# Layer 0's one-hot picks take the row of numbers from free PSUM columns, and its sums lie 131 columns apart

## The chip, the cores and the metric

One Trainium2 chip, one of its cores. The metric is the device time of one execution in microseconds (us); of a kernel run several times it is the median. The engines of the core are TensorE (PE in the profile, its weight loads PEld), VectorE (DVE), ScalarE (ACT), GpSimd (POOL) and SyncE (SP).

## What is computed

A graph network of two layers on 50,000 nodes and 50,000 edges, 128 features each, all in float32. The edges are sorted by their receiver `dst`; the senders `src` are random.

```python
h = relu(layernorm(x))
transf = h @ W_node + b_node
msgs = norm * relu(transf[src] + edge_attr @ W_edge + b_edge)      # norm from the degrees of src and dst
agg = segment_sum(msgs, dst) + relu(transf + root) / degree(dst)
x = x + relu(agg)                                                  # layer 0
h = relu(layernorm(x))
agg = segment_sum((h * n)[src], dst) * n                           # n = max(degree(dst), 1) ** -0.5
out = concat([h, agg]) @ weight + bias
x = x + out / norm(out)                                            # layer 1
```

## The kernel before

The rows are cut into 98 groups of 4 tiles (T = 4) of 128 rows; nodes and edges are cut alike. The kernel has a first part (counts of the senders, layernorm and the table of node rows, written to memory, up to about 305 us), then layer 0 (about 305 to 864 us) and layer 1 (to the end). Each engine has its own instruction stream, written out by hand as one "step" for each group, with stages of several groups interleaved in a step (`grp(i, u, lag)` gives the group that a stage handles, `lag` steps behind the newest). Semaphores order the engines.

Layer 0, for each group:
- GpSimd issues four indirect DMAs (`gather`, line 613): 128 rows each of the node table by the column of indices `src_use` in SBUF, into `gath`, a ring of 8 groups. Its stream in layer 0 holds nothing else. It may run 7 groups ahead of the messages and waits for the gather of four groups before.
- TensorE multiplies the edges by `we` (L1064), adds the gathered rows through a product with the identity (L1137); ScalarE turns the bank into messages in a ring in SBUF (L1296), 128 features and 3 more columns each (WM = 131).
- VectorE makes the picks (line 866): a one-hot matrix of 128x128 for each tile and each of two (for 13 "wide" groups: three) message tiles that can hold its receivers. A pick instruction compares the row of numbers 0 to 127, `iota`, with the positions `rel`, for four tiles at once: 512 output elements per partition, both inputs in SBUF and both read with steps of zero.
- TensorE sums the messages by `sums` (L1108), 8 products of 131 columns per message tile, into one of two pairs of PSUM banks: banks 2 and 3 for even groups, 6 and 7 for odd ones. Tile j's sums start at column 256 j of the pair, so each bank holds two tiles.
- VectorE takes the 3 extra columns of all four tiles from the pair (`scales`, L899, one instruction), joins the sums with `q` into `v` (L918, four instructions), adds `xb` (L932, `x1`, 512 elements, two inputs in SBUF), and takes the statistics (L941, then L903, L913, L924, L926, L936). ScalarE makes `q` from the scales (L1274) and the normalised `h` (L1306), both are stored.

VectorE's step in its order is: scales (L899), aggregates of the group before (L903), picks for the group two ahead (L866; they wait for the sums of the group two before them, which used the same buffer), reciprocal (L913), `v` (L918), L924 and L926, `x1` (L932), L936, statistics (L941). The sums of a group wait for its picks, the messages of three groups on, and the `v` of the group two before.

Layer 1 makes its picks by the same function, with its gathers (POOL L613, `ring<-table`) beside them; its sums go to banks 4 and 5, four tiles of 128 columns in a bank. Among its VectorE instructions are L954 (a tensor_tensor of 512 elements, one input in PSUM, one in SBUF), L983 (a tensor_scalar of 512 elements from PSUM), and L996 (four scalar_tensor_tensors of 128 elements, two inputs in SBUF).

```python
def pair(par):
    return banks[:, (2, 6)[par]:(2, 6)[par] + 2, :].rearrange("p b f -> p (b f)")
```

Of the kernel before, what the change touches and what calls it, by code (L numbers as in the profile page):

```python
# [12 lines left out]
P = 128  # L13
D = 128
NODES = 50000
T = 4
# [16 lines left out]
WM = D + COLS  # L33
# [3 lines left out]
def gnn_kernel(nc: bass.Bass, x, edgeT, srcT, dstT, dst_cur, dst_next, dst_first, group_tile_in, tile_no_in,  # L37
# [3 lines left out]
    ALU = mybir.AluOpType  # L41
# [18 lines left out]
    with ctx:  # L60
# [15 lines left out]
        iota = sb("iota", [P, TILES + 4])  # L76
# [16 lines left out]
        count = sb("count", [P, 2, HIGH + 1], f16)  # L93
# [6 lines left out]
        scales = sb("scales", [P, TILES, COLS])  # L100
# [191 lines left out]
            return nc.tensor.matmul(out[:, 0:size], low_hot[:, g % 4, :, j], high_hot[:, g % 4, j, 0:size],  # L292
                                    start=first, stop=last, skip_group_check=True)

        def pair(par):

            return banks[:, (2, 6)[par]:(2, 6)[par] + 2, :].rearrange("p b f -> p (b f)")

        def scale_of(which, n, j):

# [383 lines left out]
        def _(dve):  # L684
# [168 lines left out]
            ins.then_inc(S["rel_used"], 1)  # L853
            dve.wait_ge(S["rel_used"], 1)
            dve.wait_ge(S["tables_rdy"], 2)

            def third_of(n):

# [1 line left out]

            rel_flat = rel[:, :, :, :].rearrange("p g w j -> p (g w j)")

            def picks(n, third, par, ready):

                def some(first, size):
                    return V.tensor_tensor(  # L866
                        pick[:, par, first:first + size, :],
                        iota[:, 0:P].unsqueeze(1).to_broadcast([P, size, P]),
                        rel_flat[:, bass.ds(n * (SPAN * T) + first, size)].unsqueeze(2).to_broadcast([P, size, P]),
                        ALU.is_equal)  # L870

                some(0, T)
                with dve.If(third > 0):
                    some(2 * T, T)
                some(T, T).then_inc(ready, 1)
# [10 lines left out]
            def layer0_step(i, u):  # L886
                last = grp(i, u, LAG + 2)
                if last:
                    m, mslot, mr = last
                    at = bass.ds(m * T, T)  # L890

                    dve.wait_ge(S["l_bn"], m + 1)
                now = grp(i, u, LAG + 1)
                if now:
                    n, slot, r = now

                    dve.wait_ge(S["seg_done"], n + 1)
                    found = pair(slot % 2).rearrange("p (j f) -> p j f", j=T)[:, :, D:WM]
                    V.tensor_scalar(scales[:, bass.ds(n * T, T), :], found, 1.0, None,  # L899
                                    ALU.add).then_inc(S["l_scale"], 1)  # L900
                if last:
                    for j in range(T):
                        ins = V.bn_aggr(mv[:, mslot, j, :], bnst[:, mslot % 2, j, :])  # L903
                    ins.then_inc(S["l_stats"], 1)
                p = grp(i, u, LAG - 1)
                if p:
                    third = third_of(p[0])

                    need(dve, S["seg_done"], p[0] - 1)
                    picks(p[0], third, p[1] % 2, S["pick_rdy"])  # L910
                if last:
                    dve.wait_ge(S["l_sd"], m + 1)
                    V.reciprocal(rstd1[:, at], sd[:, mslot, :]).then_inc(S["l_rs"], 1)  # L913
                if now:
                    dve.wait_ge(S["q_rdy"], n + 1)
                    dve.wait_ge(S["l_scale"], n + 1)
                    for j in range(T):
                        ins = V.scalar_tensor_tensor(v[:, j, :], pair(slot % 2)[:, j * 256:j * 256 + D],  # L918
                                                     scale_of(1, n, j), q[:, slot % 2, j, :],
                                                     ALU.mult, ALU.add)  # L920
                    ins.then_inc(S["v_rdy"], 1)
                if last:
                    dve.wait_ge(S["l_rs"], m + 1)
                    V.scalar_tensor_tensor(nb1[:, at], mv[:, mslot, :, 0], -1.0, rstd1[:, at],  # L924
                                           ALU.mult, ALU.mult).then_inc(S["l_nb"], 1)
                    V.tensor_tensor(sc1[:, mslot, :], rstd1[:, at], scales[:, at, 2], ALU.mult)  # L926
                if now:
                    dve.wait_ge(S["v_rdy"], n + 1)

                    dve.wait_ge(S[f"xl_in{slot}"], 16 * (r + 1))  # L930
                    need(dve, S[f"x1_out{slot}"], 16 * r)
                    V.scalar_tensor_tensor(x1[:, slot, :, :], v[:, :, :], 0.0, xb[:, slot, :, :],  # L932
                                           ALU.max, ALU.add).then_inc(S["x1_rdy"], 1)
                if last:
                    dve.wait_ge(S["l_nb"], m + 1)
                    V.tensor_tensor(bi1[:, mslot, :], nb1[:, at], scales[:, at, 2], ALU.mult).then_inc(  # L936
                        S["l_coef"], 1)
                if now:
                    dve.wait_ge(S["x1_rdy"], n + 1)
                    for j in range(T):  # L940
                        ins = V.bn_stats(bnst[:, slot % 2, j, :], x1[:, slot, j, :])  # L941
                    ins.then_inc(S["l_bn"], 1)
# [4 lines left out]
            def layer1_step(i, u):  # L947
# [11 lines left out]
                if n:  # L959
                    n, slot, r = n  # L960
                    third = third_of(n)

                    need(dve, S["o_seg"], n - 1)
                    picks(n, third, slot % 2, S["o_pick"])
                n = grp(i, u, 2)
                if n:
                    n, slot, r = n
# [43 lines left out]
        def _(pe):  # L1011
# [88 lines left out]

                return pe.value_load(wide[0:1, bass.ds(n, 1)], min_val=0, max_val=1)

            def sums(layer, place, third, par, out, done):

                w, apart = ((WM, 256), (D, D))[layer]

                def add(j, k):
                    return mm(out[:, j * apart:j * apart + w], pick[:, par, k * T + j, :],  # L1108
                              ring_flat[:, k * w:][:, bass.ds(place[j], w)],
                              start=k == 0 and j * apart % 512 == 0, stop=True, skip_group_check=True)  # L1110

                for j in range(T):
                    add(j, 0)
                    if j < T - 1:
                        add(j, 1)
                with pe.If(third > 0):
                    for j in range(T):
                        add(j, 2)
                add(T - 1, 1).then_inc(done, 1)

            def layer0_step(i, u):
# [17 lines left out]
                if n:  # L1139
                    third = third_of(n[0])  # L1140
                    n, slot, r = n

                    pe.wait_ge(S["pick_rdy"], n + 1)
                    if isinstance(n, int):
                        pe.wait_ge(S["msg_rdy"], min(n + REACH, GROUPS))
                    else:
                        pe.wait_ge(S["msg_rdy"], n + REACH)
                    need(pe, S["v_rdy"], n - 1)
                    sums(0, place, third, slot % 2, pair(slot % 2), S["seg_done"])


            pe.wait_ge(S["tables_rdy"], 2)
# [8 lines left out]
            def layer1_step(i, u):  # L1161
# [29 lines left out]
                if m:  # L1191
# [13 lines left out]
                        pe.wait_ge(S["o_again"], i + (u + REACH - 2) // 8 + 1)  # L1205

                    need(pe, S["o_agg"], n - 1)
                    sums(1, place, third, slot % 2, bank[4 + slot % 2], S["o_seg"])


            pe.wait_ge(S["v_rdy"], GROUPS)
# [222 lines left out]
```

## Time and profile before

| | us |
|---|---|
| median of 3 runs | 1410.8 |
| the runs, from and to | 1409.3 to 1413.5 |
| profiled execution: its time | 1409.1 |
| its span, from the first to the last instruction | 1407.3 |
| TensorE busy in it | 1204.4 (86%) |
| VectorE | 1145.7 (81%) |
| GpSimd | 1048.4 (74%) |
| ScalarE | 992.6 (71%) |
| layer 0's first and last gather start at | 309.5 and 830.1 |
| layer 1's first gather starts at | 865.1 |

The shares are averages over three parts with different limits; for this change the stretch of layer 0 is to be read by itself. In the rows, a time at the start of a line is that of the instruction's start, in us from the start of the span; "x" is a count.

### The profile page before, as it was taken

To read this page: it belongs to the slowest core of one execution; us is meant where nothing else is said; L and a number is where in the kernel's file an instruction comes from. 1 tells how busy PE (TensorE), PEld (TensorE's weight loads), DVE (VectorE), ACT (ScalarE), POOL (GpSimd) and SP (SyncE) were. 2 spreads that over 40 slices of the span, in tenths; PEclk is the share of its full clock that TensorE was granted. 3 is DMA by queue.
4 is the path that set the end of the run, shared out by engine and by line. 5 is a ranking of instruction groups with operands and counts; after the bars stand their busy time and mean duration, and the time that the engine had idled before them with its cause. 6 is when DMAs were issued, how large, how long until landed. Compare 5 with 4: busy or idle time off the path is not lost. (4 is left out here: it accounts for less than half of the span.)

```text
span 1407.3 us, 35206 instructions
## 1 busy us (share of the span) xinstructions
PE 1204.4 (86%) x8474; PEld 985.1 (70%) x8474; DVE 1145.7 (81%) x4434; ACT 992.6 (71%) x3437; POOL 1048.4 (74%) x1327
## 2 busy tenths in 40 slices
PE   6886999976999888898888980799989998999997
PEld 3435777753776666576666760699988888988987
DVE  8997777684999988988888993488887787988887
ACT  6874777742778878788787883467776676777676
POOL 5876999967777777777777743777777777777771
PEclk9997999987999999999999996999999999999999
DMA  4004999944999999999999984155555555555553
GB/s 129 1 1 145 292 286 287 286 164 128 295 299 321 325 287 308 313 291 291 303 294 295 297 266 146 52 152 147 158 155 153 152 150 149 159 154 151 149 157 107
DMA packets 267867, 288.27 MB, mean 205 GB/s; under 512 B 27227, under 2 KB 179654, under 8 KB 267658
## 3 DMA queue, kind: packets, MB, share of 16 engines
q1 hardware_dynamic: 148490, 131.12, 30.9%
q10 hardware_dynamic: 94080, 102.99, 21.0%
q0 software_dynamic: 25088, 51.63, 15.1%
q8 instruction: 101, 1.65, 0.5%
q14 instruction: 108, 0.88, 0.2%
HBM read 182.66 MB, written 102.96 MB: 203 GB/s over the span
## 5 line engine op out<-in xcount | busy, mean ns | idle before, releaser
L1108 PEld LDWEIGHTS bank<-ring,pick 128*128 128x128 f32 x3344 | 405.1, 195 | 158.1 <-issue 156.8
L613 POOL DMA_INDIRECT ring<-table,src_use x392 | 392.4, 1001 | 153.4 <-issue 143.0
L1108 PE MATMUL bank<-ring,pick 128*128 x3344 | 428.6, 283 | 82.8 <-DMA ring<-table,src_use 34.3
L613 POOL DMA_INDIRECT gath<-table,src_use x392 | 402.4, 1026 | 129.2 <-issue 120.4
L866 DVE TENSOR_TENSOR pick<-iota,rel 128x512 f32<-128x512 f32 x418 | 269.7, 690 | 146.4 <-PE bank L1108 112.5
L1334 ACT ACTIVATE agg<-bank,scales 128x128 f32<-128x128 f32 x392 | 111.8, 368 | 158.2 <-PE bank L1108 158.2
L639 POOL TENSOR_SCALAR h<-xb,rs,nb 128x128 f32<-128x128 f32 x392 | 171.5, 449 | 15.3 <-DVE nb L769 15.0
L1274 ACT ACTIVATE q<-ya,scales 128x128 f32<-128x128 f32 x392 | 125.3, 390 | 68.9 <-DVE scales L899 57.8
L1306 ACT ACTIVATE h<-x,bi,sc 128x128 f32<-128x128 f32 x392 | 161.4, 494 | 0.6 <-ACT h L1306 0.5
L1064 PE MATMUL bank<-w,hT 128*128 128x128 f32 x784 | 156.1, 281 | 1.6 <-DVE hT L983 1.0
L1137 PE MATMUL bank<-gath,ident 128*128 128x512 f32 x196 | 111.3, 652 | 52.7 <-DMA gath<-table,src_use 52.5
L1064 PE MATMUL bank<-w,aT 128*128 128x128 f32 x784 | 152.1, 276 | 0.0
L1064 PEld LDWEIGHTS bank<-w,hT 128*128 128x128 f32 x784 | 119.2, 192 | 7.9 <-issue 4.4
L1064 PEld LDWEIGHTS bank<-w,aT 128*128 128x128 f32 x784 | 119.3, 192 | 0.0
L1361 ACT ACTIVATE junk<-x 128x128 f32<-128x128 f32 x392 | 115.9, 309 | 2.3 <-DVE x L954 2.3
L1296 ACT ACTIVATE ring<-bank,gath 128x128 f32<-128x128 f32 x418 | 116.0, 358 | 0.0
L1064 PE MATMUL bank<-we,edge 128*128 128x128 f32 x784 | 115.5, 291 | 0.0
L1064 PE MATMUL bank<-wn,hT 128*128 128x128 f32 x784 | 114.9, 290 | 0.0
L996 DVE SCALAR_TENSOR_TENSOR x<-x,inv,xb 128x128 f32<-128x128 f32 x392 | 111.7, 348 | 3.4
L1064 PEld LDWEIGHTS bank<-we,edge 128*128 128x128 f32 x784 | 96.6, 194 | 22.8 <-issue 22.8
L1064 PEld LDWEIGHTS bank<-wn,hT 128*128 128x128 f32 x784 | 96.1, 193 | 22.6 <-issue 22.6
L918 DVE SCALAR_TENSOR_TENSOR v<-bank,scales,q 128x128 f32<-128x128 f32 x392 | 108.6, 339 | 0.1
(132 smaller groups left out, 2066.6 us busy)
## 6 DMA issues: line engine op xcount, KB each, us to landing
xb<-in_x SPq DMA_DIRECT2D x196, 256.0 KB, 4.6
table<-ya ACTq DMA_DIRECT2D x98, 258.0 KB, 3.9
ya<-table SPq DMA_DIRECT2D x98, 258.0 KB
edge<-in_edgeT SPq DMA_DIRECT2D x98, 256.0 KB
x_dram<-x ACTq DMA_DIRECT2D x98, 256.0 KB, 3.7
table<-h ACTq DMA_DIRECT2D x98, 256.0 KB
xb<-x_dram SPq DMA_DIRECT2D x98, 256.0 KB
out<-x ACTq DMA_DIRECT2D x98, 256.0 KB
```

The source lines that it names most:

```text
L613: pool.indirect_dma_start(out=dst, out_offset=None, in_=table, in_offset=bass.IndirectOffsetOnAxis(ap=col, axis=0)).then_inc(landed, 16)
L639: ins = G.tensor_scalar(h[:, slot, j, :], xb[:, g % 8, j, :], rs[:, slot, j:j + 1], nb[:, slot, j:j + 1], ALU.mult, ALU.add)
L866: return V.tensor_tensor(pick[:, par, first:first + size, :], iota[:, 0:P].unsqueeze(1).to_broadcast([P, size, P]), rel_flat[:, bass.ds(n ...
L996: ins = V.scalar_tensor_tensor(x1[:, slot, j, :], x1[:, slot, j, :], inv[:, slot, j:j + 1], xb[:, eighth(u, 7), j, :], ALU.mult, ALU.add)
L1064: ins = mm(out_bank[:, j * D:(j + 1) * D], rows[:, j * P:(j + 1) * P], w, start=b is None and j == 0 and w is pairs[0][1], stop=True, skip ...
L1108: return mm(out[:, j * apart:j * apart + w], pick[:, par, k * T + j, :], ring_flat[:, k * w:][:, bass.ds(place[j], w)], start=k == 0 and j ...
L1137: mm(edge_bank(slot)[:, :], ident[:, :], gath[:, eighth(u, 1), :, 0:D], start=False, stop=True, skip_group_check=True).then_inc(S["sum_rdy ...
L1274: ins = A(q[:, slot % 2, j, :], ya[:, slot, j, 0:D], ACT.Relu, scale=scale_of(0, n, j))
L1296: ins = A(msgs[:, place, 0:D], edge_bank(slot)[:, j * D:(j + 1) * D], ACT.Relu, scale=gath[:, eighth(u, 1), j, D:D + 1])
L1306: ins = A(h[:, slot, j, :], x1[:, slot, j, :], ACT.Relu, bias=bi1[:, slot, j:j + 1], scale=sc1[:, slot, j:j + 1])
L1334: ins = A(agg[:, slot % 2, j, :], bank[4 + slot % 2][:, j * D:(j + 1) * D], ACT.Copy, scale=scale_of(2, n, j))
L1361: ins = A(junk[:, j, :], x1[:, slot, j, :], ACT.Square, accum_out=ss[:, slot, j:j + 1])
```

## The change

In layer 0, tile j's sums now start at column 131 (j mod 2) of bank 2 (or 6) for j = 0 and 1, and of bank 3 (or 7) for j = 2 and 3. A bank's columns from 262 on are then free, and columns 384 to 511 of banks 2 and 6 get a copy of the row of numbers, once, by two linked copies of VectorE before layer 0. Layer 0's picks read the row from the bank of their own parity in place of SBUF; layer 1's keep the row in SBUF. The instruction that takes the scales becomes two, one for each bank, with the semaphore on the second. `v` reads its sums at their new columns. Layer 1's sums stay where they were.

```diff
-        def pair(par):
-
-            return banks[:, (2, 6)[par]:(2, 6)[par] + 2, :].rearrange("p b f -> p (b f)")
+        def sum_bank(par, half):
+
+            return bank[(2, 6)[par] + half]
+
+        iota_at = 3 * P
+
+        def sums_out(layer, par, j):
+
+            if layer == 0:
+                return sum_bank(par, j // 2)[:, j % 2 * WM:j % 2 * WM + WM]
+            return bank[4 + par][:, j * D:(j + 1) * D]
...
             dve.wait_ge(S["tables_rdy"], 2)
+            for par in range(2):
+                link(V.tensor_copy(sum_bank(par, 0)[:, iota_at:iota_at + P], iota[:, 0:P]))
...
-            def picks(n, third, par, ready):
+            def picks(n, third, par, count, ready):
 
                 def some(first, size):
                     return V.tensor_tensor(
                         pick[:, par, first:first + size, :],
-                        iota[:, 0:P].unsqueeze(1).to_broadcast([P, size, P]),
+                        count.unsqueeze(1).to_broadcast([P, size, P]),
...
-                    found = pair(slot % 2).rearrange("p (j f) -> p j f", j=T)[:, :, D:WM]
-                    V.tensor_scalar(scales[:, bass.ds(n * T, T), :], found, 1.0, None,
-                                    ALU.add).then_inc(S["l_scale"], 1)
+                    for half in range(2):
+                        found = sum_bank(slot % 2, half)[:, 0:2 * WM].rearrange("p (j f) -> p j f", j=2)[:, :, D:]
+                        ins = V.tensor_scalar(scales[:, bass.ds(n * T + 2 * half, 2), :], found, 1.0, None,
+                                              ALU.add)
+                    ins.then_inc(S["l_scale"], 1)
...
-                    picks(p[0], third, p[1] % 2, S["pick_rdy"])
+                    picks(p[0], third, p[1] % 2, sum_bank(p[1] % 2, 0)[:, iota_at:iota_at + P], S["pick_rdy"])
...
-                        ins = V.scalar_tensor_tensor(v[:, j, :], pair(slot % 2)[:, j * 256:j * 256 + D],
+                        ins = V.scalar_tensor_tensor(v[:, j, :], sums_out(0, slot % 2, j)[:, 0:D],
...
-                    picks(n, third, slot % 2, S["o_pick"])
+                    picks(n, third, slot % 2, iota[:, 0:P], S["o_pick"])
...
-                w, apart = ((WM, 256), (D, D))[layer]
+                w, in_bank = ((WM, 2), (D, 4))[layer]
 
                 def add(j, k):
-                    return mm(out[:, j * apart:j * apart + w], pick[:, par, k * T + j, :],
+                    return mm(sums_out(layer, par, j), pick[:, par, k * T + j, :],
                               ring_flat[:, k * w:][:, bass.ds(place[j], w)],
-                              start=k == 0 and j * apart % 512 == 0, stop=True, skip_group_check=True)
+                              start=k == 0 and j % in_bank == 0, stop=True, skip_group_check=True)
```

## Rows read from the trace of the kernel before

**Rows 1.** Busy time by stretch: length, engines, TensorE's granted clock, DMA share, GB/s
```profile
330.00:493.00 163.00, 146.32 (x917) 109.91 (x917) 137.54 (x583) 123.83 (x431) 125.53 (x124) 0.97 0.93 292
493.00:831.00 338.00, 291.41 (x1764) 220.12 (x1764) 294.27 (x1278) 270.31 (x914) 260.59 (x255) 0.96 0.96 297
```

**Rows 2.** Layer 0's gathers: ns min/median/max, first, last start; busy us, mean ns, idle
```profile
L613 POOL DMA_INDIRECT gath<-table,src_use x392: 940/944/2787, 309.5 to 830.1; - x196
...
L613 POOL DMA_INDIRECT gath<-table,src_use x392 | 402.4, 1026 | 129.2 <-issue 120.4 <-DMA gath<-table,src_use 6.7 <-ACT ring L1296 2.1
```

**Rows 3.** TensorE by line in the two stretches: busy, mean ns, idle before and releaser
```profile
L1137 PE MATMUL bank<-gath,ident 128*128 128x512 f32 x66 | 35.1, 615 | 4.6 <-DMA gath<-table,src_use 4.6
...
L1137 PE MATMUL bank<-gath,ident 128*128 128x512 f32 x128 | 75.1, 670 | 45.8 <-DMA gath<-table,src_use 45.6
```

**Rows 4.** Timeline of layer 0, GpSimd and VectorE: start, length
```profile
601.46 1.29 DVE L866 TENSOR_TENSOR pick<-iota,rel 128x512 f32<-128x512 f32 x2 [0.31 <-issue]
...
601.64 1.33 POOL L613 DMA_INDIRECT gath<-table,src_use  x1 [0.30 <-issue]
...
603.27 0.94 POOL L613 DMA_INDIRECT gath<-table,src_use  x1 [0.30 <-issue]
```

**Rows 5.** GpSimd's timeline: layer 0's first gather, first and last lengthened beside picks
```profile
309.49 2.79 POOL L613 DMA_INDIRECT gath<-table,src_use  x1 [10.06 <-issue]
...
333.62 1.46 POOL L613 DMA_INDIRECT gath<-table,src_use  x1 [0.30 <-issue]
...
824.73 1.29 POOL L613 DMA_INDIRECT gath<-table,src_use  x1 [0.30 <-issue]
```

**Rows 6.** Timeline, layer 0: an addition of `xb` and the gather that starts inside it
```profile
448.53 0.69 DVE L932 SCALAR_TENSOR_TENSOR x<-v,xb 128x512 f32<-128x512 f32 x1
...
448.94 1.09 POOL L613 DMA_INDIRECT gath<-table,src_use  x1 [0.31 <-issue]
```

**Rows 7.** Timeline, layer 1, VectorE and GpSimd
```profile
999.44 1.29 DVE L866 TENSOR_TENSOR pick<-iota,rel 128x512 f32<-128x512 f32 x2 [0.48 <-PE bank L1108]
...
1001.16 0.69 DVE L983 TENSOR_SCALAR hT<-bank 128x512 f32<-128x512 f32 x1
1001.76 0.17 DVE L990 RECIPROCAL inv<-nrm 128x4 f32<-128x4 f32 x1
...
1003.02 0.68 DVE L954 TENSOR_TENSOR x<-bank,b_rows 128x512 f32<-128x512 f32 x1
...
1000.25 1.30 POOL L613 DMA_INDIRECT ring<-table,src_use  x1 [0.30 <-issue]
...
1003.10 0.94 POOL L613 DMA_INDIRECT ring<-table,src_use  x1 [0.30 <-issue]
```

**Rows 8.** Additions of `xb`: all of layer 0, then the first stretch alone
```profile
L932 DVE SCALAR_TENSOR_TENSOR x<-v,xb x98: 675/686/735, 352.2 to 855.8; 128x512 f32<-128x512 f32 x98
...
L932 DVE SCALAR_TENSOR_TENSOR x<-v,xb x27: 675/685/735, 362.2 to 491.6; 128x512 f32<-128x512 f32 x27
```

**Rows 9.** Picks of the first stretch, then of layer 0 (four of layer 1 included)
```profile
L866 DVE TENSOR_TENSOR pick<-iota,rel x60: 678/688/744, 359.8 to 489.8; 128x512 f32<-128x512 f32 x60
...
L866 DVE TENSOR_TENSOR pick<-iota,rel x213: 677/687/758, 333.6 to 867.3; 128x512 f32<-128x512 f32 x107
```

**Rows 10.** VectorE's timeline, parts of steps of the first stretch
```profile
415.89 0.17 DVE L899 TENSOR_SCALAR scales<-bank 128x12 f32<-128x12 f32 x1
415.98 0.37 DVE L903 BATCH_NORM_AGGREGATE mv<-bnst 128x2 f32<-128x6 f32 x4
...
420.62 0.17 DVE L899 TENSOR_SCALAR scales<-bank 128x12 f32<-128x12 f32 x1
```

**Rows 11.** Busy time in a stretch of 20 us: last the clock, DMA share and GB/s
```profile
460.00:480.00 20.00, 16.93 (x106) 12.49 (x106) 18.83 (x86) 17.24 (x59) 15.43 (x16) 1.00 1.01 323
```

**Rows 12.** VectorE's timeline before layer 0: a linked instruction and the next
```profile
101.35 0.27 DVE L724 TENSOR_TENSOR bsum<-brow 3x128 f32<-3x128 f32 x1
101.66 0.28 DVE L725 TENSOR_TENSOR bsum<-brow 3x128 f32<-3x128 f32 x1
```

More of the change, by code:

```diff
@@ L1101, in third_of, with sums @@
                 return pe.value_load(wide[0:1, bass.ds(n, 1)], min_val=0, max_val=1)
-            def sums(layer, place, third, par, out, done):
-                w, apart = ((WM, 256), (D, D))[layer]
+            def sums(layer, place, third, par, done):
+                w, in_bank = ((WM, 2), (D, 4))[layer]
                 def add(j, k):
-                    return mm(out[:, j * apart:j * apart + w], pick[:, par, k * T + j, :],
+                    return mm(sums_out(layer, par, j), pick[:, par, k * T + j, :],
                               ring_flat[:, k * w:][:, bass.ds(place[j], w)],
-                              start=k == 0 and j * apart % 512 == 0, stop=True, skip_group_check=True)
+                              start=k == 0 and j % in_bank == 0, stop=True, skip_group_check=True)
                 for j in range(T):
@@ L1148, in layer0_step @@
                     need(pe, S["v_rdy"], n - 1)
-                    sums(0, place, third, slot % 2, pair(slot % 2), S["seg_done"])
+                    sums(0, place, third, slot % 2, S["seg_done"])
             pe.wait_ge(S["tables_rdy"], 2)
@@ L1207, in layer1_step @@
                     need(pe, S["o_agg"], n - 1)
-                    sums(1, place, third, slot % 2, bank[4 + slot % 2], S["o_seg"])
+                    sums(1, place, third, slot % 2, S["o_seg"])
             pe.wait_ge(S["v_rdy"], GROUPS)
```

## The prediction

> **What bounds the kernel now.** I read the page first, then busy time by stretch, then the single instructions of layer 0 on GpSimd and VectorE side by side. The change touches layer 0 alone, from about 310 to 864 us. By the shares no engine is full there: in the longer stretch VectorE is busy 294 of 338 us, TensorE 291, GpSimd 261 [rows 1]. The GpSimd figure misleads. Its 392 gathers have a median of 944 ns and about 0.30 us stands before each, in which it waits for nothing that the profile names: 129.2 us of idle time, all but 9 of it "issue" [rows 2]. An undisturbed gather thus takes 0.94 + 0.30 = 1.245 us of its stream, and the stream runs without a pause from the first to the last: (830.1 - 309.5) / 391 = 1.331 us each [rows 2]. So GpSimd is full, at 5.33 us a group.
>
> Two stretches differ. In the first, GpSimd still has the lead of gathers it issued before VectorE's first picks at 333.6; TensorE waits only 4.6 us for gathered rows. From about 493 us on it waits 45.8 us for them [rows 3]. The additions of `xb` show the pace: 26 steps in 491.6 - 362.2 = 129.4 us, 4.98 us each, in the first stretch [rows 8]; then 69 steps in 855.8 - 491.6 = 364.2 us, 5.28 us each, near GpSimd's 5.33. Two thirds of layer 0 go at GpSimd's pace, the rest at VectorE's.
>
> Why is a gather 1.331 us and not 1.245? Its mean is 1026 ns, 82 ns above the median, 32 us over 392 [rows 2]. A gather at 601.64 takes 1.33 us; a pair of picks has been running since 601.46 and its second ends at 602.75. The next takes 0.94 again [rows 4]. I laid all gathers after 330 us beside VectorE's instructions: 73 gathers of over 1.0 us start while a pick runs (first and last in [rows 5]) and are 25.5 us longer than the median in sum; four more have no VectorE record beside them (1.3 us); ten start inside an addition of `xb` (L932), 2.5 us in sum, the first in [rows 6]. The first 14 gathers hold the remaining 2.9 us, 1.85 of it in the very first [rows 5]. Of 63 gathers that start during `v` (L918, one input in PSUM) none is lengthened. So a pick that is running holds a starting gather back until it ends, about 0.35 us at a time.
>
> **GpSimd's side of the change.** The new picks have one input in PSUM and one in SBUF. Layer 1 has their counterpart: L954, a tensor_tensor of the same 512 elements from PSUM and SBUF. A gather that starts 0.08 us into it takes 0.94 us, one beside a pick of the same stretch 1.30 [rows 7]; over layer 1, 54 gathers start during L954 and none is longer than 1.0 us. I take the stalls beside picks as gone: 25.5 + 1.3 = 26.8 us, less about 1 for gathers that then meet L932. GpSimd's last gather starts at 830.1 - 26 = 804 us. From the last gather to the last addition of `xb` it was 855.8 - 830.1 = 25.7 us; by GpSimd alone that addition comes at 829.8, 26 us earlier.
>
> The Trainium skill, SBUF — State Buffer, section "Who interferes with whom", has it that a VectorE instruction with two SBUF inputs contends with a GpSimd one that reads SBUF, and one with a single SBUF input does not. By it L996 in layer 1, four instructions with two SBUF inputs each, should lengthen gathers too; 48 start during it and none is longer, so an instruction of 128 elements is too short to show, and I count on L932 and picks alone.
>
> **VectorE's side.** With GpSimd out of the way, VectorE's own step is next, so what the change adds there counts in full. (a) One more instruction for the scales in each step. Its duration is 0.17 us, but its neighbour starts 0.08 us after it (415.89 to 415.98) [rows 10], so it adds 0.08, before `q` and the picks, on the path of the step. Below: nothing, if `q` covers it; above 0.17. I take 0.08. (b) The pick from PSUM. A pick now takes 687 ns and two together 1.29, so 0.60 from start to start [rows 7]. L954 takes 0.68 and L983, also from PSUM, lets its successor start after 0.60 (1001.16 to 1001.76) [rows 7]. I take no difference. No row shows PSUM columns read four times over with a step of zero, so that price is bounded: below by nothing, above by the longest pick of all, 758 ns, 0.07 more [rows 9], the nearest row for a hindered read. (c) `v` has the same operands at other columns: nothing. (d) TensorE writes the same 131 columns to other places in as many products. No row shows a sum that starts at an odd column; what covers it is TensorE's idle time, 338 - 291 = 47 us in the longer stretch or 0.7 us a group [rows 1], most of it the wait for rows that goes away. I take nothing; only above 0.7 us a group would it cost. (e) The two linked copies before the first pick: a linked instruction of that size takes 0.31 us to the next start (101.35 to 101.66) [rows 12], 0.6 us for both, on VectorE's path. (f) The picks read a bank that the sums of that group's parity write, but they wait for those sums already, as the buffer did; no wait is added.
>
> Beside (b) stands a rule that speaks against this change. The Trainium skill, VectorE: DVE Perf Modes, section on the errata, gives a fixed 58 cycles to an instruction from SBUF and 120 to one from PSUM, at 0.96 GHz 65 ns more for each pick. By that estimate 209 picks would cost 13.5 us and the gain would be near 4 us. The rows do not agree: L954 and L983 from PSUM take no longer than a pick from SBUF.
>
> VectorE's pace when it waits for no gather comes from the first stretch: 4.98 us a step, with 60 picks in 27 groups [rows 9], so six wide ones. The third pick costs 0.60, 3.6 us over the 26 steps: (129.4 - 3.6) / 26 = 4.84 us for an ordinary step. Layer 0 has 213 - 4 = 209 picks [rows 9], 196 and 13 wide. By VectorE the last addition of `xb` comes at 352.2 + 0.6 + 97 x (4.84 + 0.08) + 13 x 0.60 = 352.8 + 477.2 + 7.8 = 837.8 us. That is later than GpSimd's 829.8, so it decides: 855.8 - 837.8 = 18.0 us gained, and 8 of GpSimd's 26 are lost to the next bound.
>
> **Memory traffic.** Each step moves the same bytes. The forecast's mean step, wide ones included, is (837.8 - 352.8) / 97 = 5.00 us, and the first stretch went at 4.98 with the DMA engines at a share of 1.01 and 323 GB/s [rows 8, 11]. They can give it, with little left.
>
> Layer 1 begins when layer 0's stores have landed, and its picks and gathers are unchanged: the whole shift carries through. Against its own execution: 1409.1 - 18.0 = 1391.1 us. The median of the runs stands 1.7 us above the profiled time, so 1392.8 us. A difference under 0.3% (4.2 us) is what a measurement of this kernel cannot tell from none.
>
> **Rivals.**
> 1. *The memory traffic becomes the bound.* For it: the share of 1.01. Against: the pace is no faster than what 26 steps of the first stretch held. If the rows came at 5.08 us for an ordinary step, the last addition would be at 352.8 + 97 x 5.08 + 7.8 = 853.4 less what the first stretch already has at 4.92 (26 x 0.16 = 4.2), so 849.2: gain 6.6, 1404 us. Chance 0.12.
> 2. *The pick from PSUM is a little dearer,* 0.07 us each: 209 x 0.07 = 14.6, gain 3.4, 1407 us. Against it L954. Chance 0.07.
> 3. *The change does not do what it says:* gathers are held by the picks' other input or their writes and stay at 1.331. Then GpSimd still decides, and 1411 us is left. Against it the 54 gathers of layer 1. Chance 0.06.
> 4. *Slower: the row read four times over.* Each of the four passes over 128 PSUM columns could pay a start of its own, at most what a short instruction from PSUM takes in all: 0.17 us, the scales [rows 10]. Three more are 0.51 us a pick, 107 us in all, 1500 us. It is slower than before by more than noise from (18.0 + 4.2) / 209 = 0.106 us a pick on, a pick of 0.79 us. Against it: passes over the row in SBUF show none of it. Chance 0.06, somewhere between 1415 and 1500.
> 5. *The gathers fall in step with L932* now that both go at about 5.0 us a group. A stall there is up to 0.45 us once a group; 98 of them are 44 us in place of 26. The last gather then starts at 848, and 25.7 on is 873.7: 1429 us. It takes a mean of over 0.08 us a group before it shows at all. For it: the near-equal periods; against: a stalled gather moves out of step itself. Chance 0.04.
>
> **How the numbers follow.** Forecast 0.65, with its own range 1384 to 1400: at best the ordinary step is 4.73 (the shortest in the first stretch, 415.89 to 420.62 [rows 10]), then GpSimd's 829.8 decides, gain 26; at worst (a) costs 0.17, 9 us more, gain 9. Rival 1 lies at 1404, rivals 2 and 3 at 1407 to 1411. Faster by over 0.3%: 0.65 and 0.12, and a little of rival 2, less what falls short: 0.77. Within: 0.13. Slower: 0.10. The range that leaves out rivals 3 to 5 and a margin of the forecast is 1384 to 1408 us.
>
> **What would show it.** Gathers of layer 0 with a mean near 0.95 us and nearly none over 1.0 beside a pick; the last starting near 804 us; layer 1's own unchanged. Picks of layer 0 at 0.68 to 0.69 us. Two scales instructions 0.08 apart. TensorE's wait for gathered rows down from 50 us to under 10. The last L932 near 838 us. The forecast is wrong if picks exceed 0.75 us, if gathers stay near 1.03, or if VectorE's steps are over 5.1 us with TensorE still waiting for rows that were issued long before.

## The result, and the profile after

The changed kernel takes 1393.1 us (median of 4 runs, 1389.9 to 1394.2), the kernel before 1410.3 us beside it: a ratio of 0.9869, 95% interval 0.9852 to 0.9887. The forecast was 1392.8 us. The time is right to 0.3 us, closer than its own runs agree with one another. That closeness is luck: the profile shows that two steps of the forecast were off, and that they cancelled.

The profiled execution of the changed kernel took 1389.9 us, its span 1388.1 us, 19.2 under the span before. All of it is layer 0's: layer 1's first gather starts at 846.1 in place of 865.1, and from there to the end of the span it is 542.0 us (542.2 before). Line numbers have moved: the gathers are L621, the picks L876, the scales L910, `v` L930, the addition of `xb` L944, the sums L1120.

Layer 0's and layer 1's gathers after, to be read against [rows 2]: ns min/median/max, first and last start.

```profile
L621 POOL DMA_INDIRECT gath<-table,src_use x392: 940/944/3000, 308.5 to 809.2; - x196
L621 POOL DMA_INDIRECT ring<-table,src_use x392: 940/944/1982, 846.1 to 1356.6; - x196
```

The page's groups for them, busy time, mean ns and the idle time before:

```profile
L621 POOL DMA_INDIRECT ring<-table,src_use x392 | 392.2, 1001 | 155.2 <-issue 148.2
...
L621 POOL DMA_INDIRECT gath<-table,src_use x392 | 382.4, 976 | 129.0 <-issue 120.5
...
L876 DVE TENSOR_TENSOR pick<-bank,rel 128x512 f32<-128x512 f32 x209 | 134.0, 686 | 23.6 <-issue 12.8
```

Layer 0's mean fell from 1026 to 976 ns; layer 1's, with picks from SBUF beside them, stayed at 1001. The stream of gathers from first to last start took 500.7 us, 520.6 before. That is 19.9 us less, and the time that gathers are held, in sum, fell by the same 19.9 us (32.7 to 12.8, in the table below). A pick from PSUM costs 686 ns in the mean, one from SBUF, in layer 1 of the same execution, 690.

The timeline of the changed kernel, GpSimd and VectorE: a gather that starts 0.56 us into a pick, and one 0.23 us into an addition of `xb`.

```profile
348.52 1.29 DVE L876 TENSOR_TENSOR pick<-bank,rel 128x512 f32<-128x512 f32 x2 [0.42 <-issue]
...
349.08 0.94 POOL L621 DMA_INDIRECT gath<-table,src_use  x1 [0.30 <-issue]
```

```profile
582.79 0.68 DVE L944 SCALAR_TENSOR_TENSOR x<-v,xb 128x512 f32<-128x512 f32 x1
...
583.02 1.27 POOL L621 DMA_INDIRECT gath<-table,src_use  x1 [0.30 <-issue]
```

The first is not held, the second is. Counted over layer 0 from 330 us on, between the start of an instruction and its recorded end, 103 gathers start during a pick and none takes over 1.0 us; before, 77 of 107 did, 26.8 us longer in sum. (These are the forecast's 73 and its four "with no VectorE record": the trace has a pick beside all 77.) But 39 start during the addition of `xb` and 27 of them are held, 9.1 us in sum; before it was 9 of 53 and 2.3 us.

The additions of `xb` after, against [rows 8]:

```profile
L944 DVE SCALAR_TENSOR_TENSOR x<-v,xb x98: 678/685/741, 350.9 to 836.7; 128x512 f32<-128x512 f32 x98
```

The first stretch is as it was (26 steps from 360.9 to 490.6, 129.7 us; 129.4 before), although each step now holds one instruction more. The gain lies behind it. TensorE's wait for gathered rows in the second stretch, against [rows 3]:

```profile
L1149 PE MATMUL bank<-gath,ident 128*128 128x512 f32 x128 | 71.4, 640 | 35.5 <-DMA gath<-table,src_use 35.3
```

It is 35 us, 45.6 before; the forecast had under 10. GpSimd still sets the pace in part of that stretch. VectorE is busier there, 311.6 of 338 us for 294.3 [rows 1].

### The profile page after: what moved, and what is told of

It is laid out like the page before. It is cut to its first block and busy times, and to the rows that moved or that the text cites. A ratio compares the mean times of both kernels' runs of the same rounds, so it can differ in the third digit from the quotient of the medians.

```text
span 1388.1 us, 35307 instructions
## 1 busy us (share of the span) xinstructions
PE 1204.0 (87%) x8474; PEld 982.9 (71%) x8474; DVE 1149.0 (83%) x4534; ACT 991.3 (71%) x3437; POOL 1029.0 (74%) x1327
## 5 line engine op out<-in xcount | busy, mean ns | idle before, releaser
L1120 PEld LDWEIGHTS bank<-ring,pick 128*128 128x128 f32 x3344 | 404.0, 195 | 159.3 <-issue 158.5
L621 POOL DMA_INDIRECT ring<-table,src_use x392 | 392.2, 1001 | 155.2 <-issue 148.2
L1120 PE MATMUL bank<-ring,pick 128*128 x3344 | 430.5, 283 | 82.6 <-DMA ring<-table,src_use 33.1
L621 POOL DMA_INDIRECT gath<-table,src_use x392 | 382.4, 976 | 129.0 <-issue 120.5
L876 DVE TENSOR_TENSOR pick<-iota,rel 128x512 f32<-128x512 f32 x209 | 135.0, 690 | 115.4 <-PE bank L1120 108.4
L876 DVE TENSOR_TENSOR pick<-bank,rel 128x512 f32<-128x512 f32 x209 | 134.0, 686 | 23.6 <-issue 12.8
L1149 PE MATMUL bank<-gath,ident 128*128 128x512 f32 x196 | 107.0, 628 | 35.5 <-DMA gath<-table,src_use 35.3
L1008 DVE SCALAR_TENSOR_TENSOR x<-x,inv,xb 128x128 f32<-128x128 f32 x392 | 111.7, 348 | 3.5
```

Of the source, the lines that this page charges most:

```text
L621: pool.indirect_dma_start(out=dst, out_offset=None, in_=table, in_offset=bass.IndirectOffsetOnAxis(ap=col, axis=0)).then_inc(landed, 16)
L876: return V.tensor_tensor(pick[:, par, first:first + size, :], count.unsqueeze(1).to_broadcast([P, size, P]), rel_flat[:, bass.ds(n * (SPAN ...
L1008: ins = V.scalar_tensor_tensor(x1[:, slot, j, :], x1[:, slot, j, :], inv[:, slot, j:j + 1], xb[:, eighth(u, 7), j, :], ALU.mult, ALU.add)
L1120: return mm(sums_out(layer, par, j), pick[:, par, k * T + j, :], ring_flat[:, k * w:][:, bass.ds(place[j], w)], start=k == 0 and j % in_ba ...
L1149: mm(edge_bank(slot)[:, :], ident[:, :], gath[:, eighth(u, 1), :, 0:D], start=False, stop=True, skip_group_check=True).then_inc(S["sum_rdy ...
```

## The experiments

Two theories were put against each other. Theory A is the forecast's: after the change VectorE's step decides all of layer 0, and whatever the change adds to it is paid 98 times. Theory B came from the trace after: GpSimd's gathers still decide, since they are now held beside the addition of `xb`, and the second scales instruction costs nothing. The kernel before ran beside each set; its median was 1412.4 us for the first four, 1415.8 for the next four and 1413.7 for the last three, so ratios are compared, and below them the lengths in the traces. Layer 0 began between 307.7 and 311.3 us from run to run; lengths from first to last start leave that out. "Held" is the sum over layer 0's gathers of what each takes above 0.943 us. In every row 2 to 4 us of it stand in the gathers before 330 us, beside no pick and no addition.

| kernel | median us | ratio to before (95%) | gathers, first to last start | additions of `xb`, first to last | held, us |
|---|---|---|---|---|---|
| before (its first profile) | | 1 | 520.6 | 503.6 | 32.7 |
| changed (its first profile) | 1393.1 | 0.9869 (0.9852 to 0.9887) | 500.7 | 485.8 | 12.8 |
| e0_after | 1389.2 | 0.9843 (0.9811 to 0.9875) | 501.6 | 487.6 | 13.7 |
| e1_pack_only | 1412.1 | 1.0004 (0.9983 to 1.0024) | 524.6 | 508.3 | 37.2 |
| e2_one_scales | 1390.8 | 0.9852 (0.9826 to 0.9878) | 501.2 | 485.9 | 13.3 |
| e3_x_psum | 1388.6 | 0.9838 (0.9812 to 0.9865) | 490.2 | 483.0 | 2.3 |
| e4_x_halves | 1390.8 | 0.981 (0.979 to 0.983) | 498.1 | 484.6 | 10.2 |
| e5_even_picks | 1406.9 | 0.9924 (0.9899 to 0.9949) | 514.8 | 499.3 | 26.9 |
| e6_x_psum_one_scales | 1390.1 | 0.9812 (0.979 to 0.9835) | 492.3 | 483.7 | 4.4 |
| e7_more_vector | 1396.2 | 0.9861 (0.9839 to 0.9883) | 501.1 | 491.7 | 13.1 |
| e8_even_steps | 1383.5 | 0.9785 (0.9765 to 0.9806) | 491.6 | 478.1 | 3.6 |
| e9_after_again | 1392.7 | 0.9853 (0.983 to 0.9876) | 500.5 | 483.7 | 12.5 |
| e10_x_psum_again | 1387.8 | 0.9825 (0.9805 to 0.9845) | 492.5 | 482.2 | 4.5 |

### e0_after

The changed kernel once more, no edit.

> The changed kernel once more, unedited, as the yardstick for the runs beside it. Expected 1393 us, a ratio of 0.987 to the kernel before, gathers of layer 0 with 12 us over their undisturbed length in sum, 9 of it beside L944 (the addition of xb).

The ratio is 0.9843, with an interval that takes in the first measurement. Gathers are held 13.7 us in sum, 10.2 of it beside the addition of `xb`, nothing beside picks: near what was expected.

### e1_pack_only

```diff
-            for par in range(2):
-                link(V.tensor_copy(sum_bank(par, 0)[:, iota_at:iota_at + P], iota[:, 0:P]))
...
-                    picks(p[0], third, p[1] % 2, sum_bank(p[1] % 2, 0)[:, iota_at:iota_at + P], S["pick_rdy"])
+                    picks(p[0], third, p[1] % 2, iota[:, 0:P], S["pick_rdy"])
```

> The sums packed 131 columns apart and the scales taken by two instructions, but the picks read the row of numbers from SBUF as before. If the gain comes from the gathers that a pick with two SBUF inputs holds back, nothing is gained: 1411 us, gathers of layer 0 with a mean near 1.026 us, some 70 of them over 1.0 us beside a pick. Rival: the new places of the sums and of v help by themselves; then part of the 17 us stays, 1393 to 1405 us.

```profile
L621 POOL DMA_INDIRECT gath<-table,src_use x392 | 406.8, 1038 | 128.1 <-issue 122.3 <-DMA gath<-table,src_use 4.9 <-ACT ring L1306 0.9
```

This row is its group of gathers: a mean of 1038 ns, 84 of them held beside a pick. The ratio is 1.0004. Its stream of gathers is 4.0 us longer than before and its holds 4.5. The packing gives nothing and costs nothing that can be measured; the whole gain is that of the input moved to PSUM.

### e2_one_scales

```diff
-                    for half in range(2):
-                        found = sum_bank(slot % 2, half)[:, 0:2 * WM].rearrange("p (j f) -> p j f", j=2)[:, :, D:]
-                        ins = V.tensor_scalar(scales[:, bass.ds(n * T + 2 * half, 2), :], found, 1.0, None,
-                                              ALU.add)
-                    ins.then_inc(S["l_scale"], 1)
+                    first = (2, 6)[slot % 2]
+                    found = banks[:, first:first + 2, 0:2 * WM].rearrange("p b (j f) -> p b j f", j=2)[:, :, :, D:]
+                    V.tensor_scalar(scales[:, bass.ds(n * T, T), :].rearrange("p (b j) f -> p b j f", j=2),
+                                    found, 1.0, None, ALU.add).then_inc(S["l_scale"], 1)
```

> The changed kernel with the scales of all four tiles taken by one instruction again (three free dimensions over the two banks). Theory A, the forecast's: VectorE's step decides, and the 0.08 us of the second instruction is paid in each of 98 steps; without it 7.8 us less than the changed kernel, 1385 us. Theory B, from the trace after: GpSimd's gathers still decide in most of layer 0 and the 0.08 us is covered by the idle time before the picks; 1393 us, within 2 us of the changed kernel.

No difference to the changed kernel: 0.9852 beside 0.9843, and the additions last 485.9 us as there. The VectorE timelines show where the 0.08 us goes. The changed kernel:

```profile
477.69 0.23 DVE L910 TENSOR_SCALAR scales<-bank 128x6 f32<-128x6 f32 x2
477.84 0.37 DVE L915 BATCH_NORM_AGGREGATE mv<-bnst 128x2 f32<-128x6 f32 x4
478.34 1.29 DVE L876 TENSOR_TENSOR pick<-bank,rel 128x512 f32<-128x512 f32 x2
```

e2_one_scales:

```profile
475.18 0.17 DVE L910 TENSOR_SCALAR scales<-bank 128x12 f32<-128x12 f32 x1
...
475.84 1.29 DVE L876 TENSOR_TENSOR pick<-bank,rel 128x512 f32<-128x512 f32 x2 [0.20 <-PE bank L1119]
```

From the scales to the picks it is 0.65 to 0.66 us in both. With one instruction the picks stand behind 0.20 us of idle time, with two behind 0.13 (477.84 + 0.37 to 478.34). So VectorE's work ahead of them does not set the picks' start. Nor do TensorE's sums, which the line names: the scales have waited for the same count of them already. The trace shows what does: the read of the flag of wide groups into a register (L869). It has three parts, of which this is the first, in the changed kernel:

```profile
L869 DVEq TENSOR_LOAD <-wide x93: 299/305/1049, 362.6 to 824.2; - x93
```

It starts 0.02 us after the scales in 86 of the 93 steps of that view, its last part ends mostly 0.57 to 0.60 us later, and the first pick starts 0.05 us after that end in all 93. The branch on the flag starts behind the first pick. The second scales instruction fits beside the read. This theory A term is zero. As GpSimd decides here, e6 repeats the test where VectorE does.

### e3_x_psum

```diff
-                        ins = V.scalar_tensor_tensor(v[:, j, :], sums_out(0, slot % 2, j)[:, 0:D],
+                        ins = V.scalar_tensor_tensor(sums_out(0, slot % 2, j)[:, 0:D], sums_out(0, slot % 2, j)[:, 0:D],
...
-                    V.scalar_tensor_tensor(x1[:, slot, :, :], v[:, :, :], 0.0, xb[:, slot, :, :],
-                                           ALU.max, ALU.add).then_inc(S["x1_rdy"], 1)
+                    for half in range(2):
+                        joined = sum_bank(slot % 2, half)[:, 0:2 * WM].rearrange("p (j f) -> p j f", j=2)[:, :, 0:D]
+                        ins = V.scalar_tensor_tensor(x1[:, slot, 2 * half:2 * half + 2, :], joined, 0.0,
+                                                     xb[:, slot, 2 * half:2 * half + 2, :], ALU.max, ALU.add)
+                    ins.then_inc(S["x1_rdy"], 1)
...
-                    need(pe, S["v_rdy"], n - 1)
+                    need(pe, S["x1_rdy"], n - 1)
                     sums(0, place, third, slot % 2, S["seg_done"])
```

> The changed kernel with v written back over the sums in PSUM, so that the addition of xb (L944) reads one input from PSUM and one from SBUF, as two instructions of 256 elements; TensorE's sums then wait for that addition in place of v. Theory B: the 9 us that gathers are held beside L944 go, the last gather of layer 0 starts near 800 us in place of 809, and the time falls by 8 us to 1385 us. Theory A: VectorE's step grows by 0.07 us, 98 times, with nothing in return: 1400 us. A rival for both: the sums' wait, 0.7 us later in the step, costs more than either, over 1400 us with TensorE waiting for L944.

```profile
L1123 PE MATMUL bank<-ring,pick 128*128 x1136 | 147.7, 283 | 35.4 <-DVE x L946 34.9 <-issue 0.2
...
L1152 PE MATMUL bank<-gath,ident 128*128 128x512 f32 x130 | 69.2, 614 | 1.8 <-issue 1.3
```

The rows are TensorE in its second stretch. The holds beside VectorE are gone (2.3 us in sum are left, 1.9 of it before 330 us), and the last gather starts at 798.0, 11 us before the changed kernel's. TensorE waits for no gathered row at all; it waits for VectorE's addition. Yet the additions end only 3 us sooner than in the changed kernel (483.0 us long for 485.8), and the median is no better than e0_after's beyond the interval. Both theories have half of it: theory B's holds were there and go, but of its 8 us most is lost, since with them gone VectorE decides. Its ordinary step is 4.80 us here (median), 4.73 and the 0.07 of the split addition.

### e4_x_halves

```diff
-                    V.scalar_tensor_tensor(x1[:, slot, :, :], v[:, :, :], 0.0, xb[:, slot, :, :],
-                                           ALU.max, ALU.add).then_inc(S["x1_rdy"], 1)
+                    for half in range(2):
+                        two = slice(2 * half, 2 * half + 2)
+                        ins = V.scalar_tensor_tensor(x1[:, slot, two, :], v[:, two, :], 0.0, xb[:, slot, two, :],
+                                                     ALU.max, ALU.add)
+                    ins.then_inc(S["x1_rdy"], 1)
```

> The changed kernel with the addition of xb (L944) as two instructions of 256 elements, both inputs still in SBUF. In the traces so far a gather that starts t after a 512-element addition ends 1.50 us after the addition's start, so it is held for 0.56 - t. If what holds it is the reading of the elements (0.53 us for 512), a half holds it for at most 0.30 - t: the 9 to 10 us beside the addition fall to 2 or 3, the last gather starts near 803 us, and VectorE's step grows by 0.07 us. The additions then end near 834 us, 1388 us, within 3 us of the changed kernel: both bounds are equal. Rival: the pair is held as one piece, the holds stay at 9 us or more and the time rises by up to 3 us.

One pair of its timeline, GpSimd and VectorE:

```profile
521.13 1.07 POOL L621 DMA_INDIRECT gath<-table,src_use  x1 [0.30 <-issue]
...
520.63 0.75 DVE L946 SCALAR_TENSOR_TENSOR x<-v,xb 128x256 f32<-128x256 f32 x2
```

This gather starts 0.50 us after the pair's start, 0.17 into the second half, and is held 0.13; another, at 516.00, starts 0.16 us into a first half and is held 0.13 as well. All 36 gathers of over 1.0 us there follow 0.30 - t within 0.02 us, t being the time since the start of the half, and none is held over 0.27 us. So the length of a hold is as expected. Their sum is not: 5.6 us where 2 to 3 were expected, since more gathers met the addition (50 starts for 39). The last gather came 498.1 us after the first, 2.6 sooner than in the changed kernel, and the time is the changed kernel's within what can be told.

### e5_even_picks

```diff
-                    picks(p[0], third, p[1] % 2, sum_bank(p[1] % 2, 0)[:, iota_at:iota_at + P], S["pick_rdy"])
+                    picks(p[0], third, p[1] % 2, iota[:, 0:P] if p[1] % 2 else
+                          sum_bank(0, 0)[:, iota_at:iota_at + P], S["pick_rdy"])
```

> The changed kernel, but only the picks of even groups read the row from PSUM; those of odd groups read SBUF. If each hold is a thing of its own pick, about half of the 73 to 83 holds beside picks come back, 13 us, all of them beside picks of odd groups, and the time is about midway, 1401 us. Rival: the gathers' phase moves so that the remaining picks catch nearly every step they can, then 1405 us and more.

40 gathers are held beside picks, all beside picks that read SBUF, 12.5 us, and 10.1 us beside the addition of `xb`. The ratio 0.9924 is about midway between 1 and the changed kernel's 0.985. The gain follows the number of picks that read PSUM.

### e6_x_psum_one_scales

The edits of e3_x_psum and e2_one_scales together.

> v written back over the sums in PSUM as in e3_x_psum, and the scales taken by one instruction again. In e3_x_psum VectorE decides (TensorE waits for no gathered row), so here the second scales instruction must show if it costs anything. Theory A, the forecast's term: 0.08 us in each of 98 steps, 7.8 us less than e3_x_psum, 1380 us, the last addition of xb near 826 us. Theory B: the idle time before the picks covers it, in this kernel too; 1388 us, the last addition within 3 us of 833.7.

Its additions last 483.7 us, e3_x_psum's 483.0, and the ordinary step is 4.80 us in both. With VectorE deciding, the second scales instruction costs nothing either. Theory A's term is refuted where it should have shown most.

### e7_more_vector

```diff
+        spare = sb("spare", [P, 4, 2, T])
...
                     V.tensor_tensor(sc1[:, mslot, :], rstd1[:, at], scales[:, at, 2], ALU.mult)
+                    for k in range(2):
+                        V.tensor_tensor(spare[:, mslot, k, :], rstd1[:, at], scales[:, at, 2], ALU.mult)
```

> The changed kernel with two more short VectorE instructions in each step, behind v, where no idle time covers them (4 elements each into a scratch tile, 0.07 to 0.08 us from start to start, 0.15 us a step). Theory A, VectorE decides throughout: 98 x 0.15 = 15 us more, 1406 us. Theory B, the two bounds lie close: VectorE's 97 ordinary steps go from 4.84 to 4.99 us, its last addition from about 830 to 844 us, GpSimd's side allows 837; so 844 decides, 5 to 7 us more than the changed kernel, 1397 us.

```profile
L947 DVE SCALAR_TENSOR_TENSOR x<-v,xb x98: 675/682/692, 354.0 to 845.7; 128x512 f32<-128x512 f32 x98
```

```profile
L1152 PE MATMUL bank<-gath,ident 128*128 128x512 f32 x132 | 67.7, 594 | 0.8 <-issue 0.8
```

These are the additions and, in the second stretch, TensorE. It waits for no gathered row there, but 35.3 us for VectorE's `v`: VectorE decides. From the first addition to the last it is 491.7 us; theory B's 844 less 351 is 493. Against 485.8, 487.6 and 483.7 in three profiles of the changed kernel that is 4 to 8 us more, not 15. By the medians it is clear of the changed kernel only as a direction: 0.9861 against 0.9843 and 0.9853, intervals that overlap; the traces carry this verdict. It also gives VectorE's pace with no wait for a gather: 491.7 / 97 = 5.07 us a step, less 0.15 is 4.92 with the wide ones.

### e8_even_steps, e9_after_again, e10_x_psum_again

The version that the experiments point to takes the holds away and adds nothing to VectorE's step. With the tiles' sums 259 columns apart over the pair of banks, 128 columns are free between the first two, and one access pattern reaches all four tiles.

```diff
-        iota_at = 3 * P
+        def pair(par):
+
+            return banks[:, (2, 6)[par]:(2, 6)[par] + 2, :].rearrange("p b f -> p (b f)")
+
+        iota_at = WM
+        step = WM + P
+
+        def tiles_of(par):
+
+            first = (2, 6)[par] * 512 - P
+            return banks[:, :, :].rearrange("p b f -> p (b f)")[:, first:first + T * step].rearrange(
+                "p (j f) -> p j f", j=T)[:, :, P:]
...
-                return sum_bank(par, j // 2)[:, j % 2 * WM:j % 2 * WM + WM]
+                return pair(par)[:, j * step:j * step + WM]
...
+                    V.tensor_scalar(scales[:, bass.ds(n * T, T), :], tiles_of(slot % 2)[:, :, D:WM], 1.0, None,
+                                    ALU.add).then_inc(S["l_scale"], 1)
...
+                    V.scalar_tensor_tensor(x1[:, slot, :, :], tiles_of(slot % 2)[:, :, 0:D], 0.0, xb[:, slot, :, :],
+                                           ALU.max, ALU.add).then_inc(S["x1_rdy"], 1)
```

`v` is written over the sums and the sums wait for `x1_rdy`, as in e3_x_psum.

> A version drawn from the experiments. The four tiles' sums lie 259 columns apart over a pair of banks, so that the 128 columns between the first two hold the row of numbers and one instruction reaches all four tiles: the scales are taken by one instruction, v is written back over the sums, and the addition of xb is one instruction of 512 elements with one input in PSUM. No gather is held by VectorE in layer 0, and VectorE's ordinary step is the shortest seen, 4.73 us (4.80 in e3_x_psum). Theory B: the last gather starts near 799 us, the last addition of xb comes 27 us later or at VectorE's 827 us, 10 us before the changed kernel's, 6 before e3_x_psum's: a ratio of 0.993 to the changed kernel run beside it. Rival: TensorE's sums, which now wait for the addition and not for v, set the pace; then no gain over e3_x_psum and steps of 4.80 us or more.

> The changed kernel, unedited, beside e8_even_steps and e10_x_psum_again as their yardstick: a ratio near 0.985 to the kernel before.

> e3_x_psum once more beside the changed kernel, since their difference (3 us by the traces, the last addition of xb at 833.7 in place of 836.7) is near what a run can tell. By theory B 2 to 5 us under the changed kernel; by theory A, VectorE's 0.07 us a step for nothing, 7 us over it.

```profile
L952 DVE SCALAR_TENSOR_TENSOR x<-bank,xb x98: 676/682/691, 354.0 to 832.1; 128x512 f32<-128x512 f32 x98
```

These are the additions of e8_even_steps. In its second stretch TensorE waits 23.4 us for them and 9.9 us for gathered rows. It takes 1383.5 us, 0.9785 of the kernel before (0.9765 to 0.9806), an interval clear of the changed kernel's beside it, 0.9853 (0.983 to 0.9876), and 1383.5 / 1392.7 = 0.993 of it, as expected. The ordinary step is 4.73 us, the gathers take 491.6 us, and of 46 gathers that start during the addition none takes over 1.0 us. The rival, that the sums' later wait sets the pace, falls. e10_x_psum_again lies between, 0.9825; its interval meets both others'.

## Why the prediction was right, and where it was not

**The mechanism was right.** A gather that starts while VectorE reads two SBUF inputs of 512 elements is held; 26.8 us of that stood beside picks, and beside picks nothing is left. In one point the forecast's reading goes too far: a hold does not last until the pick ends, still less the pair. The gather in [rows 4] starts 0.18 us after the first pick and is held 0.39 us, to 0.57 us after that pick's start. e1_pack_only shows that this alone is the gain, e5_even_picks that it goes by the number of picks. By the Trainium skill, SBUF — State Buffer, section "Who interferes with whom", a VectorE instruction with two SBUF inputs contends with a GpSimd one that reads SBUF and one with a single SBUF input does not: the traces agree, 27 of 39 held beside the addition from SBUF, none over 1.0 us of 46 beside the same addition from PSUM in e8_even_steps. Of the 12 others, three start within 0.02 us of the addition's start and nine 0.51 us or more behind it.

**The pick's price was right:** no dearer from PSUM, 686 ns for 690, and two take 1.29 us as before. Rivals 2 and 4 fall, and with them the rule of the Trainium skill, VectorE: DVE Perf Modes, section on the errata, by which each pick would have cost 65 ns more.

**The gathers' new holds were mis-sized.** The forecast let "about 1" us go to gathers that then meet the addition of `xb`; it was 9.1 - 2.3 = 6.8. This is rival 5 in a mild form. In the trace before, 26 gathers started 0.60 to 0.61 us after an addition did, too late to be held by it. 22 of them are the second gather after one that a pick had held, as here in the kernel before:

```profile
641.98 1.29 DVE L866 TENSOR_TENSOR pick<-iota,rel 128x512 f32<-128x512 f32 x2 [0.20 <-issue]
...
644.43 0.69 DVE L932 SCALAR_TENSOR_TENSOR x<-v,xb 128x512 f32<-128x512 f32 x1
...
642.07 1.41 POOL L613 DMA_INDIRECT gath<-table,src_use  x1 [0.30 <-issue]
...
645.04 0.94 POOL L613 DMA_INDIRECT gath<-table,src_use  x1 [0.30 <-issue]
```

The hold ends at a fixed time after its pick, and two gathers later the next start is 3.06 us after the first pick (645.04 - 641.98), while the addition stands at 2.45. So a pick's hold sets the phase of the gathers in VectorE's step, and that phase happened to spare the addition. Without the picks' holds the gathers drift over it, 0.34 us for each of 27. The last gather started 500.7 us after the first; the forecast's 804 less 309.5 was 494.5.

**The second scales instruction was mis-sized:** 0.08 us a step, 7.8 us in all, in place of nothing (e2, e6). The forecast had named the other end, and took the wrong one: the trace before shows 0.2 us of idle time ahead of the picks in the same step (the 0.20 in the lines above), and that was the cover to look for.

**So the wrong engine was named.** Without the 0.08 the forecast's own formula for VectorE gives 352.8 + 97 x 4.84 + 7.8 = 830.1; e7_more_vector's pace gives 350.9 + 97 x 4.92 = 828, and e8_even_steps' additions took 478.1 us, where the formula has 97 x 4.84 + 7.8 = 477.3. GpSimd's side, which was to end at 829.8, ended at 809.2 + 27.5 = 836.7, and that decided: 6.2 us too little on the stream of gathers and 1.8 on the way from the last gather to the last addition (27.5 for 25.7), less 1.0 by which the first gather started sooner. The forecast's 837.8 is 1.1 from it only by luck, as 7.8 us too much on one engine met 6.9 too little on the other. The last us went the same way: the profiled time fell by 19.2 us, not 18.0, and the median stood 3.2 us above it, not 1.7. The sign that failed in the profile is TensorE's wait for rows: 35 us, not under 10.

**The copies and the memory traffic.** The two copies take 0.62 us, as forecast; the first pick started 0.2 us later than before while layer 0's first gather started 1.0 us sooner, less than the 3.6 us by which that start varies between profiles, so their share in the path stays open. Rival 1 did not occur: the additions of e8_even_steps went at 478.1 / 97 = 4.93 us with the same bytes. Rival 3 is refuted by the result.

## What to carry to other kernels

Where GpSimd issues gathers without a pause, look at what VectorE runs when one starts: here an instruction of 256 or 512 elements with both inputs in SBUF held it, and moving one input to PSUM, even a constant in free columns, ended that at no cost to VectorE. Remove all such instructions together, because the holds of one set the phase in which the gathers meet the next. And before pricing an added short instruction, look for idle time in front of the next instruction in its queue, and write down both engines' ends: two that lie within 1% can change places with any mis-sized term.

## What the runs showed of the hardware

The length of a hold was not expected to be so regular. Beside a 512-element addition from SBUF, a gather that starts t after it (0.05 to 0.5 us) is 0.56 - t us longer: it takes 1.45 us at 0.06, 1.27 at 0.23, 1.10 at 0.40. Beside a pick with both inputs in SBUF it is the same, 0.57 - t from the start of the pick that is running (1.33 at 0.18 [rows 4]). Beside 256 elements it is 0.30 - t. The hold thus ends about 0.12 us before the addition's recorded end (0.685 us), and it grows by 0.26 us with 256 elements more. When both start together the addition waits instead: 0.72 to 0.74 us in place of 0.68 to 0.69. An instruction that starts while a gather is already running is not lengthened: in the trace before, 66 additions and 271 picks from SBUF did so, and none took over 0.70 us.

The forecast took it from layer 1's L996, four instructions of 128 elements with two SBUF inputs, that such an instruction is too short to hold a gather. The trace does not show that. Of 60 gathers that start during L996 before the change, 34 start within 0.01 us of the third instruction's start and the other 26 start 0.26 us or more into one of the four. A start at the first of these places is not held beside an addition of `xb` either (none of 12 in the trace before), and 0.26 us into one of its halves of 256 elements a hold is down to 0.04 us. After the change (L1008) one of 68 starts in between, at 0.14 us, and it is held 0.08 us. What 128 elements do is open.

A short VectorE instruction ahead of the picks is free up to 0.08 us at least, since the picks start 0.65 us after the scales whether one or two instructions take them: they wait for a register read of about 0.58 us that starts with the scales. The 0.13 us still idle there in the changed kernel would by estimate take one more such instruction.
